# Sums of a graph kernel signalled three chunks at a time

**Trace summary.** One profiled execution on the slowest core, in us unless ns is written; L12 is line 12 of the kernel. 1 busy time (PEld: TensorE's weight loads), 2 busy tenths in 40 slices (PEclk: granted clock), 3 DMA queues, 4 the chain that ended last, 5 costly groups with the idle time before them and its releaser, 6 DMA issues.

```text
span 2121.4 us, 37503 instructions
## 1 busy us (share of the span) xinstructions
PE 1905.8 (90%) x12908; PEld 1774.6 (84%) x12908; DVE 1520.2 (72%) x2802; ACT 1473.1 (69%) x1626; POOL 1525.4 (72%) x1581
## 2 busy tenths in 40 slices
PE   0799989999999999999989999999989989999997
PEld 0589989888888888889888888888888888888887
DVE  7597876776786776786786686686687687677646
ACT  1478777777777767767767777767777777767773
POOL 1677777777777777777777777777777777777760
PEclk9999999999999999999999999999999999999999
DMA  5654444444444444544544544444444444444443
GB/s 219 150 155 106 110 102 106 109 102 107 109 100 107 111 98 107 111 103 106 112 98 106 112 101 106 106 106 105 106 106 104 107 102 105 106 100 102 108 104 111
DMA packets 246736, 235.00 MB, mean 111 GB/s; under 512 B 27081, under 2 KB 241779, under 8 KB 245907
## 3 DMA queue, kind: packets, MB, share of 16 engines
q0 software_dynamic: 225072, 204.97, 43.5%
q1 hardware_dynamic: 21475, 27.60, 4.1%
HBM read 219.66 MB, written 12.80 MB: 110 GB/s over the span
## 4 chain that ended last, share of the span: by engine, by line
PE 54%; DMA 26%; POOL 10%; issue 5%; DVE 2%; SPq 1%; ACT 1%; ACTq 0%; DVEq 0%; POOLq 0%
DMA xg<-xtab,srcT 25%; PE tb L553 24%; PE ps L525 22%; POOL xg L455 10%; PE ps L531 7%; SPq L324 1%; PE tb L512 1%; PE tb L513 0%; DVE lst L1027 0%; DVE same L769 0%; DVE agg L721 0%; DMA eth<-in_edge_type_dram 0%; ACT xT L640 0%; DVE agg L1051 0%; DVE both L783 0%
## 5 line engine op out<-in xcount | busy, mean ns | idle before, releaser
L455 POOL DMA_INDIRECT xg<-xtab,srcT x1563 | 1521.2, 973 | 533.6 <-PE ps L531 256.3
L632 ACT ACTIVATE agg<-ps 128x390 f32 (+1 forms) x1563 | 1441.0, 925 | 598.9 <-PE ps L531 472.2
L842 DVE TENSOR_SCALAR onehot<-iota,segT,vT 128x456 fp32r<-128x456 f32 x1563 | 1121.2, 743 | 334.4 <-PE ps L531 324.2
L553 PE MATMUL tb<-agg,wsb 128*128 128x144 f32 x6370 | 1135.5, 304 | 1.3 <-issue 1.3
L525 PE MATMUL ps<-onehot,xg 128*128 128x390 f32 (+1 forms) x3126 | 977.3, 395 | 149.2 <-DMA xg<-xtab,srcT 138.8
L553 PEld LDWEIGHTS tb<-agg,wsb 128*128 128x128 f32 x6370 | 870.6, 191 | 1.4 <-issue 1.4
L525 PEld LDWEIGHTS ps<-onehot,xg 128*128 128x128 f32 x3126 | 480.9, 190 | 264.2 <-DMA xg<-xtab,srcT 220.7
L531 PEld LDWEIGHTS ps<-onehot,xg 128*128 128x128 f32 x2930 | 542.3, 190 | 3.9
L531 PE MATMUL ps<-onehot,xg 128*128 128x66 f32 x2930 | 449.5, 235 | 0.0
L863 DVE SCALAR_TENSOR_TENSOR tmph<-iota,lastg,tb 128x72 f32<-128x72 f32 x98 | 27.9, 285 | 143.0 <-PE tb L553 140.9
L769 DVE TENSOR_TENSOR same<-rel 128x1536 bf16<-128x1536 f16 x104 | 98.8, 953 | 0.0
(11 more groups left out here) (113 smaller groups left out, 341.9 us busy)
## 6 DMA issues: line engine op xcount, KB each, us to landing
xg<-xtab,srcT POOLq DMA_INDIRECT x1563, 2.8
xtab<-agg SPq DMA_DIRECT2D x4, 1536.0 KB
hinit<-H SPq DMA_DIRECT2D x1, 3125.0 KB, 10.6
agg<-in_x_dram SPq DMA_DIRECT2D x4, 768.0 KB, 7.3
out_dram<-agg SPq DMA_DIRECT2D x6, 448.0 KB, 3.0
dsth<-in_dst_dram SPq DMA_DIRECT2D x23, 64.0 KB
eth<-in_edge_type_dram SPq DMA_DIRECT2D x23, 64.0 KB
srcr<-in_src_dram SPq DMA_DIRECT2D x12, 64.0 KB
```

Source lines behind the costliest of these rows:

```text
L455: pool.indirect_dma_start(out=xg[c % RING][:], out_offset=None, in_=xtab.bitcast(F32R), in_offset=bass.IndirectOffsetOnAxis(ap=srcT[t % 2] ...
L553: ins = nc.tensor.matmul(o, wsb[:, r * F:(r + 1) * F], pair_rhs(p, r), start=(r == 0), stop=(r == R - 1))
L632: nc.scalar.activation(agg_group(g)[:, bass.ds(off, n), :], ps[c % NPS][:, 0:n * R].rearrange("f (n r) -> f n r", r=R), ACT.Copy).then_inc ...
L842: nc.vector.tensor_scalar(onehot[o][:].rearrange("p (a b) -> p a b", a=3), iota3[:, :, 0:IW], segT[t % 2][:, k:k + 1], vT[t % 2][:, k:k + ...
```

**Timings so far.**

- time, median of 3 runs: 2125.78 us (2124.41 to 2127.99)
- the profiled execution, its own time: 2123.07 us
- span of its profile: 2121.4 us
- PE busy (TensorE matmul): 1905.8 us, 90%
- PEld busy (TensorE weight load): 1774.6 us, 84%
- DVE busy (VectorE): 1520.2 us, 72%
- ACT busy (ScalarE): 1473.1 us, 69%
- POOL busy (GpSimd): 1525.4 us, 72%

**Reference program.**

```python
# x (6250, 128) f32; src, dst (200000,) int32, sorted by dst; edge_type (200000,) in 0..64
seg = dst * R + edge_type                          # R = 65
sums = segment_sum(x[src], seg, N * R).reshape(N, R, F)
cnt = segment_sum(ones, seg, N * R).reshape(N, R, 1)
agg = sums / maximum(cnt, 1)
h = einsum('nri,rio->no', agg, W_rel) + x @ W_root + bias + x @ W_res + b_res
h = relu((h - mean(h)) * rsqrt(var(h) + EPS) * gamma + beta)   # over the nodes
out = layernorm(x + h)                                         # over the features
```

**Change tried.** A new constant `SIG = 3`. From the 33rd chunk on, TensorE raises `agg_ps` only behind the last chunk of each three (counted within a pair of 32, so a pair ends in a group of two), and behind the very last chunk. `sums_of(c)` is the count at which chunk `c` is surely summed; all who waited for `c + 1` now wait for `sums_of(c)`. The six banks, their order, and the wait for `evac` are as before; with the signals they are in effect two halves of three.

```diff
+SIG = 3
@@
+    def signals(c):
+        i = c % (2 * GC)
+        return c < 2 * GC or i % SIG == SIG - 1 or i == 2 * GC - 1 or c == NCH - 1
+
+    def sums_of(c):
+
+        if c < 2 * GC:
+            return c + 1
+        return 2 * GC + (c // (2 * GC) - 1) * ceil_div(2 * GC, SIG) + c % (2 * GC) // SIG + 1
@@ GpSimd, the gather
                 if c >= RING:
-                    pool.wait_ge(agg_ps, c - RING + 2)
+                    pool.wait_ge(agg_ps, sums_of(c - RING + 1))
@@ TensorE, aggregate
-                ins.then_inc(agg_ps, 1)
+                if signals(c):
+                    ins.then_inc(agg_ps, 1)
@@ ScalarE, evacuate
-                act.wait_ge(agg_ps, c + 1)
+                act.wait_ge(agg_ps, sums_of(c))
@@ VectorE, columns of the next turn
                 if t >= 2:
-                    dve.wait_ge(agg_ps, TC * (t - 1))
+                    dve.wait_ge(agg_ps, sums_of(TC * (t - 1) - 1))
@@ VectorE, one_hot
                 if c >= NOH:
-                    dve.wait_ge(agg_ps, c - NOH + 2)
+                    dve.wait_ge(agg_ps, sums_of(c - NOH + 1))
@@ VectorE, the general path
-                dve.wait_ge(agg_ps, NCH)
+                dve.wait_ge(agg_ps, sums_of(NCH - 1))
```

**Estimate beforehand.** The prediction took GpSimd's fixed gather pitch of 1.24 us to bound the kernel; +1.2 us at the end, with up to 1 us more near the start, gave 2127.2 us, range 2122.5 to 2133.

**After the run.** The edit hardly moved the run time (+0.49%).

The changed kernel takes 2138.42 us (median of 9 runs, 2134.28 to 2139.79), the kernel before beside it 2127.55 us (10 runs, 2121.93 to 2129.0): ratio 1.0049, 95% interval 1.0039 to 1.0060. It is slower by 10.9 us. The profiled execution of after took 2137.11 us.

A forecast was written before the change was run, and what follows sets the result against it.

The forecast's parts named there:

- GpSimd bounds the kernel: Where the change acts: gathers at a fixed pitch of 1.24 us, 1563 times; TensorE and ScalarE have slack.
- Nothing is removed from GpSimd's pitch: In GpSimd's gathers: the change takes nothing off the fixed pitch of 1.24 us.
- the strongest way to slower: Gathers beside long VectorE operations: bursts of one-hots move a fifth more onto them, about 2138 us; slower overall had chance 0.18.
- the ring: Gather slots: freed up to two chunks later, 2.5 us of 22, costing at most about 1 us near 115 us.
- the end: After the last sums: ScalarE evacuates the last three chunks together, so about 1.2 us are lost.

**Why the prediction was wrong.**

**The cause of the loss.** The changed kernel is 10.9 us slower (2127.55 to 2138.42 us), and most of that is VectorE's new rhythm. It now gets leave for three one-hots at a time and idles up to 3.3 us between (1.9 before), so its long bf16 comparisons and sums start at other points of GpSimd's pitch (one gather every 1.24 us). A gather at whose start such an operation is under way is longer by about what is left of it: a comparison with 0.48 us left made a gather of 0.94 us last 1.29 us. With VectorE alone on coarse waits the kernel took 2131.77 us against 2125.25 (6.5 us, ratio 1.0032, 1.0021 to 1.0043). With all of the change but VectorE's part and the rarer signals the ratio was 1.0012 (1.0002 to 1.0023), which leaves 0.37% or 7.9 us for these two. With the long operations left out of both kernels their distance shrank from 10.9 to 3.0 us, and in the profiled executions the gathers' sums were nearly equal (1472.2 and 1471.2 us).

**GpSimd bounds the kernel: right.** GpSimd issues a gather every 1.24 us, and that was said to set the pace. In the two profiled executions, which are 14.0 us apart, the last gather's start moved by 10.9 us, from 2058.8 to 2069.7 us.

**"Nothing is removed from GpSimd's pitch": the step that failed.** It was read as "nothing is added". The prediction saw that the gathers' mean (973 ns) lies above their median (938 ns), 54 us in all, and put it down to long VectorE operations, but kept those 54 us constant in the sum. With VectorE's part of the change alone the kernel lost 6.5 us. The profiled gathers took 7.6 us more, 978 ns each, but three kernels whose VectorE waits as before also showed sums 5.6 to 7.8 us above the one of before, so that difference is in part scatter of single executions. The route was named as the strongest way to slower, with a fifth of the 54 us added and a time of about 2138 us. That the measured time is 2138.42 us is luck in the size: the route itself gave 6.5 to 7.9 us, and the ring and the end the rest. What should have tipped the weight: the wait that the change coarsens is the very one that times VectorE, and the stretching depends on when VectorE's operations start, not on how many there are. Its direction isn't plain from the profile of before. Of the 44 longest sums (128x2048, 1.23 us each) after 230 us, 22 began in the first 0.3 us of a gather, where they are nearly free, in the kernel before, and 12 after. But 14, 17 and 19 did in the three other kernels whose VectorE waits chunk by chunk, and 13 with VectorE alone on threes (counted from the traces). So the phases lean the way of the times, but not clearly, and why waiting for threes makes them worse isn't settled.

**The ring, "at most about 1 us": too small.** A slot is reused 18 gathers later, 22 us, and a gather lands in 2.8 us, which was taken for slack. But from the 25th to the 43rd gather GpSimd waits for TensorE at every second one, so there TensorE is the full ring behind, and the coarser wait is paid once, in the first gathers that it applies to: two waits of 1.61 and 1.66 us, 2.7 us more than the fixed gap of 0.30 us. With GpSimd's wait alone coarsened the kernel was 0.15% slower (0.07 to 0.24%). Later the slack is real, and no gather waits longer than about the fixed gap.

**The end, 1.2 us: about right.** ScalarE was to copy the last three chunks in a row, and the last transform, which waits for them, to start that much later. It starts 1.5 us later against the last gather. With ScalarE's wait alone coarsened the time is the same (ratio 1.0001, 0.9992 to 1.0011). In the profiled execution a stretch of TensorE at 1.2 GHz instead of 2.4 added 1.7 us more to the last transform (17.86 against 16.18 us); the three other kernels in which ScalarE waits for threes showed 16.19 to 16.21 us, so that part is not the change's in every run.

**The sum.** In ratios, VectorE's wait alone 0.32%, GpSimd's 0.15% and ScalarE's 0.01% give 0.48% against 0.49% measured. Each is known to about 0.1%, so the match is closer than it has a right to be; VectorE's part with GpSimd's and ScalarE's together (0.12%) gives 0.44%. TensorE signalled every chunk in all of these, and no run changed its signals alone: what they bring or cost is only known to be small, within some 0.1 to 0.2% (2 to 4 us). What also stays open is whether another order of VectorE's work would put its operations on the free phases; that wasn't tried.

**What to carry to other kernels.**

Where one engine's fixed pitch bounds the kernel, look at mean against median of its instructions. Here nearly all of the difference was contention (49.0 us of about 54 went when VectorE's long operations were left out), and a change that only retimed VectorE moved it, though no work was added and VectorE was busy for 70 to 72% of the time only. A single profile can mislead about the size: kernels with the same timing of VectorE showed gathers' sums of 1521 to 1529 us. The slack of a ring is to be read where the engine that fills it waits, here at the start, and not in the steady state. Coarser signals can pay only if signalling or waiting costs something on the engine that sets the pace; here the gap between gathers was 0.30 us with or without them.

**What the runs showed of the hardware.**

- A gather of 128 rows (0.94 us) is stretched by what is left of a long bf16 operation when it starts: a 128x1536 comparison (0.95 us) with 0.48 us left made it 1.29 us, a 128x2048 sum (1.22 us) with 0.75 us left 1.56 us. In all 158 such gathers of the kernel before (after 230 us) the stretch is what is left less about 0.13 us, to within 0.1 us. A sum that starts 0.13 us behind the gather's start leaves it at 0.94 us and isn't itself lengthened (1.23 us).
- GpSimd holds VectorE up too, but only about the start of a gather: in the kernel before, a sum that began 0.002 us into a gather took 1.26 us and one at 0.03 us took 1.24 us, while all others took 1.22 to 1.23 us. The Trainium skill ("SBUF — State Buffer", "Who interferes with whom") says that the one that starts first gets the ports for its whole instruction. For VectorE's operations the traces agree; for the gather they don't, since a sum beginning 0.13 us into its 0.94 us didn't wait.
- Leaving the long operations out took 50.9 us off the kernel (2125.25 to 2074.35 us), 49.0 us of it from the gathers' busy time. The kernel's runs scatter over 9.3 us with them (2119.6 to 2128.9 us, 21 runs) and over 2.4 us without (2073.1 to 2075.5 us), but the changed kernel without them over 4.8 us (2074.1 to 2078.9 us), four runs each; that the scatter comes with the contention isn't shown.
- TensorE was granted 1.2 instead of 2.4 GHz for some 3.4 us in the last transform of one execution (0.53 and 0.62 in two stretches of 2 us), after 2.4 us in which it did nothing but wait for ScalarE. It was granted 2.4 GHz after the same wait in the profiled executions of three other kernels whose last copies also stood in a row.
